# Graph attention: chunks of eight edge slots in rounds of four, with the old state copied into place by ScalarE

## The chip, the cores and the metric
The kernel runs on one core of a Trainium2 chip. The metric is the time of one execution on the device in microseconds. The engines are TensorE (PE), VectorE (DVE), ScalarE (ACT), GpSimd (POOL) and SyncE (SP); each follows its own list of instructions and waits for the others by semaphores.

## The reference
A graph of 3125 nodes with 64 features each and 103125 edges (50000 random pairs in both directions and one loop per node, sorted by destination). Two residual blocks follow each other: `x = x + L0(relu(layernorm(x)))`, three GIN layers with edge weights, and `x = x + L1(relu(layernorm(x)))`, three graph attention (GAT) layers. The change touches the GAT layers alone. Each has 8 heads and computes, for every node, a softmax over its incoming edges (and itself) and the weighted sum of the neighbours' rows:

```python
xw = (x @ W).reshape(n_nodes, H, C)
al_s = einsum('nhc,hc->nh', xw, a_src); al_d = einsum('nhc,hc->nh', xw, a_dst)
logits = leaky_relu(al_s[src] + al_d[dst], 0.2)
m = segment_max(logits, dst)
e = exp(logits - m[dst])
out = segment_sum((e / segment_sum(e, dst)[dst])[:, :, None] * xw[src], dst)
x = silu(batchnorm(out + bias + x @ adj_w + adj_b))
```

The outputs of the three layers are 256, 256 and 128 wide.

## The kernel before
**Preparation.** The nodes are ranked by their number of incoming edges, largest first, and split into 26 tiles (T) of 128 nodes, one node on each partition; the last tile holds no node. In the GIN stage `list_tile` writes lists of edges to HBM (`ell_d`): for each tile as many chunks as its largest degree needs, a chunk holding SLOTS = 4 source indices for each of the 128 nodes and, as a fifth number, the chunk's tile. Nodes with fewer edges get indices of padding rows. The number of chunks is rounded up to whole rounds of RING = 6 (`rounds`, L1471).

**A GAT layer.** TensorE multiplies the features by the weights, with the two attention vectors folded in, so that each node has a row of `width` = 264 numbers (136 in layer 2): 8 heads of c = 32 (16) features and the head's source logit in place c. POOL scatters these rows to a table in HBM (L487). Then POOL, in a loop of `rounds` (`chunk_gathers`), gathers for each chunk one row per partition and slot, by one indirect DMA per slot (L483): 128 rows of 264 numbers into one of six buffers `rows[u]`. Before a chunk it takes one unit of the semaphore `rows_free`; after every third chunk it waits for the next list (`known_list`), since ScalarE loads lists for LISTED = 3 chunks at a time (L755).

**VectorE** keeps a running maximum `m_all`, the rows' sums `sums` (with the sum of the weights in place c of each head) and the destination logits `sd` for all nodes in `acc`, and handles each chunk in two steps. `weigh` (L1544) waits for the chunk's rows, copies the old maximum into slot 4 of `lrel` (L1549), adds the logits (L1550), applies the leaky relu (L1551), takes the new maximum over the four slots and the old one (L1552) and subtracts it (L1553). ScalarE then takes the exponentials twice, once into PSUM (`exp_ps`, L791) and once into place c of each row (L792). `fold` (L1556) multiplies the old sums by the exponential of the old maximum's difference (`shrink`, L1560), the rows by their weights (L1562), adds the slots in two halvings (L1568) and adds the result to the sums (L1571). The loop weighs chunk u + 1 before it folds chunk u, so the exponentials of a chunk are taken while VectorE still folds the one before. `link` makes an instruction signal its end and the next one wait for it.

```python
dve.wait_ge(exp_done, u + 1)
weigh((u + 1) % RING, after, turn + (u + 1) // RING)
fold(u, now)
```

After the loop come the reciprocal of the weights' sums (L1595), the means, batch normalisation and silu, which end the layer; the next layer's rows are made from them. In layer l, ScalarE also evacuates the residual product `x @ adj_w` (L783) before it starts on the exponentials.

Of the kernel before, what the change touches and what calls it, by code (L numbers as in the profile page):

```python
# [30 lines left out]
P = 128  # L31
# [4 lines left out]
HEADS = 8  # L36
TILES = -(-N // P)
T = TILES + 1
# [18 lines left out]
LRELU_SLOPE = 0.2  # L57
# [60 lines left out]
def take(eng, sem, n=1):  # L118

    eng.wait_ge(sem, n)  # L120
    eng.sem_inc(sem, -n)  # L121


def program(nc, a, out, debug):
# [18 lines left out]
    with ExitStack() as ctx:  # L143
        def sb(name, shape, dt=F32):
            return ctx.enter_context(nc.sbuf_tensor(name, shape, dt))

        def sem(name):
            return ctx.enter_context(nc.semaphore(name))
# [91 lines left out]
        ell = [ell_list[u // LISTED][:, u % LISTED * CHUNK:(u % LISTED + 1) * CHUNK] for u in range(RING)]  # L240
        rows_all = sb("rows_all", [P, RING * SLOTS * max(gat_row)])
        rows = [rows_all[:, u * SLOTS * max(gat_row):(u + 1) * SLOTS * max(gat_row)] for u in range(RING)]
        zero_row, junk_a = rows_all[0:1, 0:NP + 1 + P], rows_all[:, 0:NP]
# [51 lines left out]
        T_ps = [banks[:, 2 + u, :] for u in range(2)]  # L295
        exp_ps = [banks[:, (0, 1, 7)[u % 3], u // 3 * 64:u // 3 * 64 + (SLOTS + 1) * HEADS].rearrange("p (r h) -> p r h", h=HEADS) for u in range(RING)]
        shrink = [exp_ps[u][:, SLOTS, :] for u in range(RING)]
        twin_ps = banks[:, 7, 0:P]
# [25 lines left out]
        ell_wrapped = sem("ell_wrapped")  # L324
        rows_free = sem("rows_free")
        rows_landed = [sem(f"rows_landed{u}") for u in range(RING)]
        tile_known = sem("tile_known")
        res_made, res_copied = ([sem(f"{n}{u}") for u in range(2)] for n in ("res_made", "res_copied"))
# [149 lines left out]
        def _(pool):  # L478
# [117 lines left out]
            def known_list(n):  # L596
                take(pool, ell_landed[n], 16)
                pool.sem_inc(tile_known, 1)

            def chunk_gathers(layer, table, width):  # L600
                with pool.Fori(0, rounds) as it:
                    for u in range(RING):
                        take(pool, rows_free)
                        for r in range(SLOTS):
                            gather(rows[u][:, r * width:(r + 1) * width], table, ell[u][:, r:r + 1])\
                                .then_inc(rows_landed[u], 16)
                        if u % LISTED == LISTED - 1:
                            known_list((u + 1) // LISTED % LISTS)

# [29 lines left out]
        def _(act):  # L639
# [122 lines left out]
            act.dma_start(ell_d[:, bass.ds(rounds * RING, RING), :], ell_d[:, 0:RING, :]).then_inc(ell_wrapped, 16)  # L762

            strip = 0
            for l in range(3):
                width, c = gat_row[l], head[l]


# [16 lines left out]

                s.activation(shrink[RING - 1], zero_t[:, 0:HEADS], ACT.Exp)
# [236 lines left out]
        def _(dve):  # L1023
# [6 lines left out]

            signal(rows_free, RING - LAG)
            for u in range(PAIR):
# [440 lines left out]

            tile_reg = [dve.alloc_register(f"tile_of_chunk{n}") for n in range(AHEAD + 1)]

            def load_tile(u):

                if u % LISTED == 0:
                    take(dve, tile_known)
                dve.reg_load(tile_reg[u % (AHEAD + 1)], ell[u][0:1, TILE_AT:TILE_AT + 1])  # L1480

            def chunk_tile(u):
                return dve.snap(tile_reg[u % (AHEAD + 1)], min_val=0, max_val=T - 1)

# [34 lines left out]
            for l in range(3):  # L1519
# [22 lines left out]
                row_h = [rows[u][:, 0:SLOTS * width].rearrange("p (r h q) -> p r h q", h=HEADS, q=c + 1) for u in range(RING)]  # L1542

                def weigh(u, tile, turn):  # L1544

                    dve.wait_ge(rows_landed[u], (turn + rounds * l + 1) * GROUP)
                    signal(ticks["dve"])
                    now = bass.ds(tile, 1)
                    v.tensor_copy(lrel[:, SLOTS, :], plane(m_all[:, now, :]))  # L1549
                    link(v.tensor_tensor(score[:, :, :], row_h[u][:, :, :, c], sd[:, now, :].to_broadcast([P, SLOTS, HEADS]), ALU.add))  # L1550
                    link(v.scalar_tensor_tensor(lrel[:, 0:SLOTS, :], score[:, :, :], LRELU_SLOPE, score[:, :, :], ALU.mult, ALU.max))  # L1551
                    link(v.tensor_reduce(plane(m_all[:, now, :]), lrel[:, :, :].rearrange("p r h -> p h r"), AX.X, ALU.max))  # L1552
                    v.tensor_tensor(ex_in[:, :, :], lrel[:, :, :], m_all[:, now, :].to_broadcast([P, SLOTS + 1, HEADS]), ALU.subtract)\  # L1553
                        .then_inc(exp_in, 1)

                def fold(u, tile):  # L1556

                    at = sums_h[:, bass.ds(tile, 1), :, :].rearrange("p a h q -> p (a h) q")
# [12 lines left out]
                    link(v.tensor_tensor(at, at, rows[u][:, 0:width], ALU.add))  # L1571

                def one_round(turn, last):

                    now = chunk_tile(0)
                    for u in range(RING):
                        if u + 1 < RING or not last:
                            after = chunk_tile((u + 1) % RING)
                            dve.wait_ge(exp_done, u + 1)
# [6 lines left out]
                if l == 0:  # L1586
                    for u in range(AHEAD):
                        load_tile(u)
                weigh(0, chunk_tile(0), 0)
                link.reset()  # L1590
                with dve.Fori(0, rounds - 1) as it:
                    one_round(it, False)
                one_round(rounds - 1, True)

                link(v.reciprocal(den[:, :, :], sums_h[:, :, :, c]))  # L1595
# [72 lines left out]
```

## Time and profile before
| what | value |
|---|---|
| median of three runs | 4765.21 us (4764.09 to 4768.43) |
| the profiled execution | 4758.95 us |
| its span, from the first to the last instruction | 4757.4 us |
| VectorE busy | 3122.5 us (66%), 8320 instructions |
| POOL busy | 2816.3 us (59%), 2943 instructions |
| ScalarE busy | 594.8 us (13%) |
| TensorE busy | 798.5 us (17%) |
| gathers of rows (L483, rows_all) | 2664, 2551.9 us busy, 958 ns each |

A busy time counts the engine's compute and, for POOL, the making of an indirect DMA's descriptors; waiting and register work are not in it. "Idle before" is the time in which the engine stood in front of an instruction, and the arrow names what ended it. "POOLq" or "ACTq" in such a place is the engine's own queue, at a wait for a semaphore. The gather of a layer's rows is one stretch of some 1120 us, and there are three.

### The profile page before, as it was taken

Reading aid. Unit: us, or ns where it says so; the run is one execution under the profiler, and the core shown is the slowest. Engines: PE = TensorE matmul, PEld = TensorE weight load, DVE = VectorE, ACT = ScalarE, POOL = GpSimd, SP = SyncE. Lnnn points to the kernel's source line nnn. Section 1 sums busy time; section 2 is a strip of 40 time slices with the busy share of each in tenths; the row PEclk is TensorE's granted clock in tenths of the full one; section 3 lists DMA queues with packets and bytes.
Section 4 is the critical chain, followed back from the end, with each engine's and each line's share of the span. In section 5 each row is a group of like instructions: output and inputs, shape, how many; then the busy total and the mean of one; then the engine's idle time right before and its main releaser. Section 6 shows DMA issues by size and latency. Waiting matters only on the chain. (4 is left out here: it accounts for less than half of the span.)

```text
span 4757.4 us, 42229 instructions
## 1 busy us (share of the span) xinstructions
PE 798.5 (17%) x8458; PEld 598.3 (13%) x8458; DVE 3122.5 (66%) x8320; ACT 594.8 (13%) x1962; POOL 2816.3 (59%) x2943
## 2 busy tenths in 40 slices
PE   0666786423000000001500000000050000000002
PEld 0555554311000000001300000000040000000002
DVE  5888651345787877787387777777735555555553
ACT  2222140012000000001300000000030000000001
POOL 3000020237777777775577777777737777777774
PEclk9776798756555555555855555555575555555555
DMA  3222277303344333343233333433302222222220
GB/s 73 93 92 94 120 314 223 129 21 100 108 108 108 108 107 107 107 108 84 70 106 107 107 107 107 107 107 107 107 30 56 56 56 56 56 56 56 56 56 25
DMA packets 183527, 451.41 MB, mean 95 GB/s; under 512 B 99993, under 2 KB 102236, under 8 KB 178631
## 3 DMA queue, kind: packets, MB, share of 16 engines
q0 software_dynamic: 122928, 318.15, 25.3%
q1 hardware_dynamic: 15672, 127.30, 7.1%
q10 hardware_dynamic: 44784, 4.00, 0.7%
q8 instruction: 97, 1.59, 0.1%
q14 instruction: 46, 0.38, 0.0%
HBM read 392.10 MB, written 57.56 MB: 95 GB/s over the span
## 5 line engine op out<-in xcount | busy, mean ns | idle before, releaser
L483 POOL DMA_INDIRECT rows_all<-gat_tab,ell_list x2664 | 2551.9, 958 | 817.8 <-issue 743.1
L1568 DVE TENSOR_TENSOR rows_all<-rows_all 128x528 f32<-128x528 f32 (+3 forms) x1332 | 675.0, 507 | 45.8
L1549 DVE COPY lrel<-acc 128x8 f32 x666 | 141.2, 212 | 848.7 <-DMA rows_all<-gat_tab,ell_list 831.1
L1562 DVE TENSOR_TENSOR rows_all<-rows_all,banks 128x1024 f32<-128x1024 f32 (+1 forms) x666 | 689.5, 1035 | 0.1
L1007 PE MATMUL banks<-ident,x_st 128*128 128x128 f32 x260 | 55.8, 299 | 3383.1 <-PEq L121 3382.9
L791 ACT ACTIVATE banks<-ex_in 128x40 f32<-128x40 f32 x666 | 138.3, 208 | 3083.8 <-ACTq L121 3083.8
L1007 PEld LDWEIGHTS banks<-ident,x_st 128*128 128x128 f32 x260 | 42.4, 205 | 3387.8 <-issue 3387.5
L483 POOL DMA_INDIRECT edges<-sw_d,edge_pick x28 | 32.3, 1154 | 410.8 <-POOLq L121 398.8
L1571 DVE TENSOR_TENSOR acc<-acc,rows_all 128x264 f32 (+1 forms) x666 | 258.8, 389 | 23.0
L1560 DVE TENSOR_TENSOR acc<-acc,banks 128x264 f32 (+1 forms) x666 | 254.0, 381 | 0.4
L865 PE MATMUL banks<-rows_all 128*128 128x52 bf16 x4992 | 189.5, 204 | 149.2 <-PEq L121 144.1
L865 PEld LDWEIGHTS banks<-rows_all 128*128 128x128 bf16 x4992 | 178.7, 108 | 174.2 <-issue 172.7
L487 POOL DMA_INDIRECT gat_tab<-row_st,row_node x78 | 77.9, 999 | 184.9 <-POOLq L121 101.7
L1267 DVE TENSOR_TENSOR rows_all<-rows_all,w_two 128x832 bf16<-128x832 bf16 x312 | 165.3, 585 | 0.0
L1552 DVE TENSOR_REDUCE acc<-lrel 128x40 f32 x666 | 148.7, 223 | 22.7
L792 ACT ACTIVATE rows_all<-ex_in 128x32 f32<-128x32 f32 x666 | 161.0, 242 | 0.0
L1553 DVE TENSOR_TENSOR ex_in<-lrel,acc 128x40 f32<-128x40 f32 x666 | 136.5, 205 | 22.8
L1550 DVE TENSOR_TENSOR score<-rows_all,acc 128x32 f32<-128x32 f32 x666 | 145.3, 218 | 0.0
L1551 DVE SCALAR_TENSOR_TENSOR lrel<-score 128x32 f32<-128x32 f32 x666 | 128.1, 192 | 23.8 <-DVE score L1550 0.2
L483 POOL DMA_INDIRECT pair<-sw_d,pick_i x27 | 32.0, 1185 | 186.4 <-POOLq L121 180.3
L1264 DVE TENSOR_TENSOR rows_all<-lane,hi_two 128x2048 bf16<-128x2048 bf16 x104 | 126.8, 1219 | 0.0
L487 POOL DMA_INDIRECT rec_d<-rec,rank_i x26 | 25.2, 970 | 148.8 <-POOLq L121 141.2
(272 smaller groups left out, 1976.0 us busy)
## 6 DMA issues: line engine op xcount, KB each, us to landing
rows_all<-gat_tab,ell_list POOLq DMA_INDIRECT x2664, 2.8
x_t<-adj_d SPq DMA_DIRECT2D x11, 3328.0 KB
y_t<-adj_d SPq DMA_DIRECT2D x11, 3328.0 KB, 11.1
adj_d<-x_t SPq DMA_DIRECT2D x7, 3328.0 KB, 10.3
adj_d<-y_t SPq DMA_DIRECT2D x6, 3328.0 KB, 10.1
ell_list<-ell_d ACTq DMA_DIRECT2D x224, 7.5 KB, 1.8
acc<-key_d SPq DMA_DIRECT2D x1, 1664.0 KB, 6.5
acc<-vec_d SPq DMA_DIRECT2D x1, 1664.0 KB, 21.8
```

The source lines that it names most:

```text
L483: return g.indirect_dma_start(out=dst, out_offset=None, in_=table, in_offset=bass.IndirectOffsetOnAxis(ap=idx, axis=0))
L791: s.activation(exp_ps[u], ex_in[:, :, :], ACT.Exp).then_inc(rows_free, 1)
L792: s.activation(rows[u][:, 0:SLOTS * width].rearrange("p (r h q) -> p r h q", h=HEADS, q=c + 1)[:, :, :, c], ex_in[:, 0:SLOTS, :], ACT.Exp) ...
L865: last = t.matmul(part_ps[n][:, q, :], hi_hot[n][:, q, :], lo_w[n][k][:, q, :], start=(k == 0), stop=(k == WEIGHT_PARTS - 1))
L1267: last = v.tensor_tensor(pairs(lo_w[n][k]), pairs(lo_hot[n]), each(w_two[u][k], PAIR * T), ALU.mult)
L1549: v.tensor_copy(lrel[:, SLOTS, :], plane(m_all[:, now, :]))
L1550: link(v.tensor_tensor(score[:, :, :], row_h[u][:, :, :, c], sd[:, now, :].to_broadcast([P, SLOTS, HEADS]), ALU.add))
L1552: link(v.tensor_reduce(plane(m_all[:, now, :]), lrel[:, :, :].rearrange("p r h -> p h r"), AX.X, ALU.max))
L1560: v.tensor_tensor(at, at, shrink[u].unsqueeze(2).to_broadcast([P, HEADS, c + 1]), ALU.mult)
L1562: made = link.mark(v.tensor_tensor(msg, msg, exp_ps[u][:, 0:SLOTS, :].unsqueeze(3).to_broadcast([P, SLOTS, HEADS, c]), ALU.mult))
L1568: link(v.tensor_tensor(low, low, high, ALU.add))
L1571: link(v.tensor_tensor(at, at, rows[u][:, 0:width], ALU.add))
```

## The change
Chunks hold SLOTS = 8 source indices per node and rounds are of RING = 4 chunks. Lists are loaded one chunk at a time, and POOL waits for the next list after every chunk. POOL starts each layer with credit for all four buffers.

A buffer `rows[u]` has a ninth slot. ScalarE copies the tile's old sums into it (`copy_sums`) and the old maximum into `lrel` (`copy_max`), both for the next chunk, and writes ones into place c of each row's heads (the second exponential is gone). For that it reads each chunk's tile number into a register of its own (`load_tile`), and at the start of a layer it fills both before VectorE begins (`state_ready`, `primed`). The exponentials go to one PSUM buffer `exp_ps` of 9 x 8.

VectorE has six operations a chunk: four in `weigh` (the copy is gone), one multiplication of all nine slots by their weights into PSUM (`msg_ps`, five banks), and one reduction over the nine slots, read with a stride of `width`, straight into `sums`. `fold` of a chunk follows `weigh` of the same chunk: no chunk is weighed ahead. After the loop VectorE waits for ScalarE's last copy (`all_summed`).

```diff
-SLOTS = 4
+SLOTS = 8
-RING = 6
+RING = 4
-LISTED = 3
+LISTED = 1
-LAG = 2
-AHEAD = 2
...
+        msg_ps = banks[:, 0:5, :].rearrange("p b n -> p (b n)")
+        exp_ps = banks[:, 5, 0:(SLOTS + 1) * HEADS].rearrange("p (r h) -> p r h", h=HEADS)
...
                         for r in range(SLOTS):
                             gather(rows[u][:, r * width:(r + 1) * width], table, ell[u][:, r:r + 1])\
                                 .then_inc(rows_landed[u], 16)
-                        if u % LISTED == LISTED - 1:
-                            known_list((u + 1) // LISTED % LISTS)
+                        known_list((u + 1) % RING)
...
+            def load_tile(u):
+                take(act, tile_known)
+                act.reg_load(tile_reg, ell[u][0:1, TILE_AT:TILE_AT + 1])
...
+                def copy_max():
+                    return s.activation(lrel[:, SLOTS, :], plane(tiles[:, next_tile(), width:width + HEADS]), ACT.Copy)
+
+                def copy_sums(u):
+                    return s.activation(old[u], plane(tiles[:, next_tile(), 0:width]), ACT.Copy)
...
+                take(act, state_ready)
+                copy_max()
+                copy_sums(0).then_inc(primed, 1)
                 with act.Fori(0, rounds) as it:
                     for u in range(RING):
+                        load_tile((u + 1) % RING)
                         take(act, exp_in)
-                        s.activation(exp_ps[u], ex_in[:, :, :], ACT.Exp).then_inc(rows_free, 1)
-                        s.activation(rows[u][:, 0:SLOTS * width].rearrange("p (r h q) -> p r h q", h=HEADS, q=c + 1)[:, :, :, c],
-                                     ex_in[:, 0:SLOTS, :], ACT.Exp).then_inc(exp_done, 1)
-                        if u % LISTED == LISTED - 1:
-                            load_list(u // LISTED, (it + 1) * RING)
+                        copy_max()
+                        s.activation(weight_of[u], unit, ACT.Copy)
+                        s.activation(exp_ps, ex_in[:, :, :], ACT.Exp).then_inc(exp_done, 1)
+                        load_list(u, (it + 1) * RING)
+                        take(act, sums_made)
+                        copy_sums((u + 1) % RING).then_inc(rows_free, 1)
+                act.sem_inc(all_summed, 1)
...
-            signal(rows_free, RING - LAG)
+            signal(rows_free, RING)
...
-                    v.tensor_copy(lrel[:, SLOTS, :], plane(m_all[:, now, :]))
...
-                    v.tensor_tensor(at, at, shrink[u].unsqueeze(2).to_broadcast([P, HEADS, c + 1]), ALU.mult)
-                    msg = row_h[u][:, :, :, 0:c]
-                    made = link.mark(v.tensor_tensor(msg, msg, exp_ps[u][:, 0:SLOTS, :].unsqueeze(3).to_broadcast([P, SLOTS, HEADS, c]), ALU.mult))
-                    load_tile((u + AHEAD) % RING)
-                    link.wait(made)
-                    half = SLOTS // 2
-                    while half:
-                        low, high = rows[u][:, 0:half * width], rows[u][:, half * width:2 * half * width]
-                        link(v.tensor_tensor(low, low, high, ALU.add))
-                        half //= 2
-                    at = tile_of(sums, tile)
-                    link(v.tensor_tensor(at, at, rows[u][:, 0:width], ALU.add))
...
+                        made = link.mark(v.tensor_tensor(msg_h, row_slots[u], exp_ps.unsqueeze(3).to_broadcast([P, SLOTS + 1, HEADS, c + 1]), ALU.mult))
+                        load_tile((u + 1) % RING)
+                        link.wait(made)
+                        v.tensor_reduce(tile_of(sums, tile), by_slot, AX.X, ALU.add).then_inc(sums_made, 1)
...
                     for u in range(RING):
-                        if u + 1 < RING or not last:
-                            after = chunk_tile((u + 1) % RING)
-                            dve.wait_ge(exp_done, u + 1)
-                            weigh((u + 1) % RING, after, turn + (u + 1) // RING)
-                        fold(u, now)
-                        now = after
+                        fold(u, weigh(u))
...
+                take(dve, all_summed)
```

## Rows read from the trace of the kernel before

**Rows 1.** Who waited for whom: us in total, times, longest us.

```profile
DVE lrel L1549 <- DMA rows_all<-gat_tab,ell_list: 831.1, 651, 10.6
POOL rows_all L483 <- issue: 743.1, 2439, 0.3
...
POOL rows_all L483 <- POOLq L121: 74.1, 223, 2.4
```

**Rows 2.** Gather stretches, layers 0 to 2: length, busy PE, PEld, DVE, ACT, POOL.

```profile
1110.40:2231.46 1121.06, 6.61 (x15) 2.17 (x14) 887.51 (x2203) 91.67 (x453) 850.83 (x888) 0.50 0.40 108
2332.09:3459.42 1127.33, 15.52 (x40) 7.15 (x38) 885.66 (x2203) 93.58 (x455) 857.15 (x888) 0.51 0.40 107
3560.39:4674.59 1114.20, 4.62 (x13) 2.10 (x11) 617.85 (x2205) 88.56 (x448) 843.88 (x888) 0.50 0.25 56
```

**Rows 3.** Timeline, the gathers of x_res: start us, us, engine, line.

```profile
1009.91 0.98 POOL L483 DMA_INDIRECT x_res<-x_d,node_i  x1 [4.21 <-issue]
...
1041.16 0.94 POOL L483 DMA_INDIRECT x_res<-x_d,node_i  x1 [0.30 <-issue]
...
1043.46 1.89 DVE L1153 TENSOR_REDUCE ln_a<-x_res 128x26 f32<-128x1664 f32 x1 [38.28 <-DMA x_res<-x_d,node_i]
```

**Rows 4.** Timeline, POOL: the first and the last gather of over 1.0 us.

```profile
1155.50 1.15 POOL L483 DMA_INDIRECT rows_all<-gat_tab,ell_list  x1 [0.30 <-issue]
...
4608.49 1.07 POOL L483 DMA_INDIRECT rows_all<-gat_tab,ell_list  x1 [0.30 <-issue]
```

**Rows 5.** Timeline, VectorE, ScalarE and POOL in a chunk of layer 0.

```profile
1697.15 0.17 DVE L1549 COPY lrel<-acc 128x8 f32 x1 [0.99 <-DMA rows_all<-gat_tab,ell_list]
...
1698.01 0.20 DVE L1553 TENSOR_TENSOR ex_in<-lrel,acc 128x40 f32<-128x40 f32 x1
...
1698.33 0.21 ACT L791 ACTIVATE banks<-ex_in 128x40 f32<-128x40 f32 x1 [4.80 <-ACTq L121]
1698.48 0.24 ACT L792 ACTIVATE rows_all<-ex_in 128x32 f32<-128x32 f32 x1
...
1699.72 1.18 DVE L1568 TENSOR_TENSOR rows_all<-rows_all 128x528 f32<-128x528 f32 x2
1700.11 1.15 POOL L483 DMA_INDIRECT rows_all<-gat_tab,ell_list  x1 [0.30 <-issue]
1700.93 0.43 DVE L1571 TENSOR_TENSOR acc<-acc,rows_all 128x264 f32 x1
```

**Rows 6.** Groups of VectorE's instructions by form: busy us, mean ns, idle before.

```profile
L1562 DVE TENSOR_TENSOR rows_all<-rows_all,banks 128x1024 f32<-128x1024 f32 x444 | 538.6, 1213 | 0.0
L1568 DVE TENSOR_TENSOR rows_all<-rows_all 128x528 f32<-128x528 f32 x444 | 314.4, 708 | 15.2
L1568 DVE TENSOR_TENSOR rows_all<-rows_all 128x264 f32<-128x264 f32 x444 | 196.0, 441 | 15.4
L1571 DVE TENSOR_TENSOR acc<-acc,rows_all 128x264 f32 x444 | 192.3, 433 | 15.4
...
L1562 DVE TENSOR_TENSOR rows_all<-rows_all,banks 128x512 f32<-128x512 f32 x222 | 150.9, 680 | 0.1
L1552 DVE TENSOR_REDUCE acc<-lrel 128x40 f32 x666 | 148.7, 223 | 22.7
...
L1153 DVE TENSOR_REDUCE ln_a<-x_res 128x26 f32<-128x1664 f32 x2 | 3.8, 1886 | 38.4 <-DMA x_res<-x_d,node_i 38.3
```

**Rows 7.** Groups of ScalarE's instructions by form: the 272 wide copy from PSUM.

```profile
L774 ACT ACTIVATE row_st<-banks 128x272 f32<-128x272 f32 x52 | 20.4, 395 | 48.5 <-ACTq L121 42.3 <-DMA gat_tab<-row_st,row_node 5.6
```

**Rows 8.** DMA issues: line, count, KB each, us to landing.

```profile
ell_list<-ell_d ACTq DMA_DIRECT2D x224, 7.5 KB, 1.8
```

**Rows 9.** Timeline, the end of the gathers and of the sums in layer 0.

```profile
2230.51 0.95 POOL L483 DMA_INDIRECT rows_all<-gat_tab,ell_list  x1 [0.30 <-issue]
...
2233.54 0.17 DVE L1549 COPY lrel<-acc 128x8 f32 x1 [0.87 <-DMA rows_all<-gat_tab,ell_list]
...
2241.38 1.45 DVE L1595 RECIPROCAL den<-acc 128x208 f32<-128x208 f32 x1 [0.24 <-DVEq L114]
```

More of the change, by code:

```diff
@@ L240, in program @@
         ell = [ell_list[u // LISTED][:, u % LISTED * CHUNK:(u % LISTED + 1) * CHUNK] for u in range(RING)]
-        rows_all = sb("rows_all", [P, RING * SLOTS * max(gat_row)])
-        rows = [rows_all[:, u * SLOTS * max(gat_row):(u + 1) * SLOTS * max(gat_row)] for u in range(RING)]
+        rows_all = sb("rows_all", [P, RING * (SLOTS + 1) * max(gat_row)])
+        rows = [rows_all[:, u * (SLOTS + 1) * max(gat_row):(u + 1) * (SLOTS + 1) * max(gat_row)] for u in range(RING)]
         zero_row, junk_a = rows_all[0:1, 0:NP + 1 + P], rows_all[:, 0:NP]
@@ L766, in _ @@
                 width, c = gat_row[l], head[l]
+                tiles = acc[:, 0:T * (width + 2 * HEADS)].rearrange("p (t w) -> p t w", w=width + 2 * HEADS)
+                old = [rows[u][:, SLOTS * width:(SLOTS + 1) * width] for u in range(RING)]
+                weight_of = [rows[u][:, 0:SLOTS * width].rearrange("p (r h q) -> p r h q", h=HEADS, q=c + 1)[:, :, :, c] for u in range(RING)]
+                unit = ones[:, 0:SLOTS * HEADS].rearrange("p (r h) -> p r h", h=HEADS)
+                def copy_max():
+                    return s.activation(lrel[:, SLOTS, :], plane(tiles[:, next_tile(), width:width + HEADS]), ACT.Copy)
+                def copy_sums(u):
+                    return s.activation(old[u], plane(tiles[:, next_tile(), 0:width]), ACT.Copy)
                 def keep_rows(step, u, turn):
@@ L1472, in _ @@
             link.reset()
-            tile_reg = [dve.alloc_register(f"tile_of_chunk{n}") for n in range(AHEAD + 1)]
+            tile_reg = [dve.alloc_register(f"tile_of_chunk{u}") for u in range(RING)]
             def load_tile(u):
-                if u % LISTED == 0:
-                    take(dve, tile_known)
-                dve.reg_load(tile_reg[u % (AHEAD + 1)], ell[u][0:1, TILE_AT:TILE_AT + 1])
+                dve.reg_load(tile_reg[u], ell[u][0:1, TILE_AT:TILE_AT + 1])
             def chunk_tile(u):
-                return dve.snap(tile_reg[u % (AHEAD + 1)], min_val=0, max_val=T - 1)
+                return dve.snap(tile_reg[u], min_val=0, max_val=T - 1)
             def in_turn(first, second):
@@ L1540, in _ @@
                 link(v.scalar_tensor_tensor(m_all[:, :, :], m_all[:, :, :], LRELU_SLOPE, m_all[:, :, :], ALU.mult, ALU.max))
-                link.reset()
[L1542 to L1548, printed above, removed]
-                    v.tensor_copy(lrel[:, SLOTS, :], plane(m_all[:, now, :]))
[L1550 to L1554, printed above, removed]
@@ L1573, in one_round @@
-                def one_round(turn, last):
-                    now = chunk_tile(0)
-                    for u in range(RING):
-                        if u + 1 < RING or not last:
-                            after = chunk_tile((u + 1) % RING)
-                            dve.wait_ge(exp_done, u + 1)
-                            weigh((u + 1) % RING, after, turn + (u + 1) // RING)
-                        fold(u, now)
-                        now = after
+                signal(state_ready)
+                row_h = [rows[u][:, 0:SLOTS * width].rearrange("p (r h q) -> p r h q", h=HEADS, q=c + 1) for u in range(RING)]
@@ new lines, in _, with weigh, fold @@
+                row_slots = [rows[u][:, 0:(SLOTS + 1) * width].rearrange("p (r h q) -> p r h q", h=HEADS, q=c + 1) for u in range(RING)]
+                msg_h = msg_ps[:, 0:(SLOTS + 1) * width].rearrange("p (r h q) -> p r h q", h=HEADS, q=c + 1)
+                by_slot = msg_ps[:, 0:(SLOTS + 1) * width].rearrange("p (r w) -> p w r", w=width)
+                take(dve, primed)
+                if l == 0:
+                    load_tile(0)
+                link.reset()
+                with dve.Fori(0, rounds) as it:
+                    def weigh(u):
+                        dve.wait_ge(rows_landed[u], (it + rounds * l + 1) * GROUP)
+                        signal(ticks["dve"])
+                        tile = chunk_tile(u)
+                        now = bass.ds(tile, 1)
+                        link(v.tensor_tensor(score[:, :, :], row_h[u][:, :, :, c], sd[:, now, :].to_broadcast([P, SLOTS, HEADS]), ALU.add))
+                        link(v.scalar_tensor_tensor(lrel[:, 0:SLOTS, :], score[:, :, :], LRELU_SLOPE, score[:, :, :], ALU.mult, ALU.max))
+                        link(v.tensor_reduce(plane(m_all[:, now, :]), lrel[:, :, :].rearrange("p r h -> p h r"), AX.X, ALU.max))
+                        v.tensor_tensor(ex_in[:, :, :], lrel[:, :, :], m_all[:, now, :].to_broadcast([P, SLOTS + 1, HEADS]), ALU.subtract)\
+                            .then_inc(exp_in, 1)
+                        return tile
+                    def fold(u, tile):
+                        dve.wait_ge(exp_done, u + 1)
+                        made = link.mark(v.tensor_tensor(msg_h, row_slots[u], exp_ps.unsqueeze(3).to_broadcast([P, SLOTS + 1, HEADS, c + 1]), ALU.mult))
+                        load_tile((u + 1) % RING)
+                        link.wait(made)
+                        v.tensor_reduce(tile_of(sums, tile), by_slot, AX.X, ALU.add).then_inc(sums_made, 1)
+                    for u in range(RING):
+                        fold(u, weigh(u))
@@ L1583, in one_round @@
                     link.reset()
                     signal(exp_done, -RING)
[L1586 to L1593, printed above, removed]
+                take(dve, all_summed)
                 link(v.reciprocal(den[:, :, :], sums_h[:, :, :, c]))
```

13 lines of the change are left out of this document (7 added, 6 removed).

## The prediction

> **What bounds the kernel now.** I read the table of waits first [rows 1]. VectorE waits 831 us in total in front of L1549, the first operation of a chunk, for gathered rows to land; POOL, in front of the gathers, waits for nothing but its own issue gap. The 223 times a semaphore stood there cost 74.1 us together, 0.33 each, the same 0.30 that stands in front of every gather, and never more than 2.4. So the gathers run back to back and VectorE follows them.
>
> Next the table of stretches, one from the first to the last gather of each layer [rows 2]. The three sum to 3362.6 us of a span of 4757.4, each holds 888 gathers, and POOL's time per gather is 1121.06/888 = 1.262, 1127.33/888 = 1.270 and 1114.20/888 = 1.255 us. Layer 2 moves 56 GB/s and layers 0 and 1 move 108, at nearly the same pace: it is a price per instruction, not per byte. The same price stands where VectorE does nothing at all: the gathers of x_res, with rows of 64 numbers, go from 1009.91 to 1041.16 in 25 periods of 1.25 us while VectorE idles for 38 us [rows 3]. So the attention costs (gathers) x 1.25 us and a little more, and what counts is how many gathers there are.
>
> **How many there are.** A chunk holds SLOTS edges of each of the 128 nodes of a tile, one gather per slot, and a tile needs its largest degree divided by SLOTS, rounded up. The inputs of the reference are fixed; the largest degrees of the 25 tiles that hold nodes, in sorted order, are 58 43 41 40 38 38 37 36 36 35 34 34 33 32 32 31 31 30 29 28 28 27 26 24 21. By four these give 219 chunks, rounded up to rounds of six 222, so 888 gathers a layer, which is the count in [rows 2]. By eight they give 116 chunks, 29 full rounds of four, so 928 gathers a layer: 40 more, because rounding to eight wastes more slots.
>
> **The change part by part.**
> Gathers: 120 more in all. At the quiet pace a layer takes 927 x 1.25 + 0.95 = 1159.7 us, three 3479.1, against 3362.6: +116.5. At the present pace it is 3362.6 x 928/888 = 3514.1: +151.5.
>
> Which pace? The excess over 1.25 has a place. Counted over the whole timeline, 165 of the 2664 gathers took more than 1.0 us, and every one ran beside L1568 or L1571, the adds of the slots, which read two SBUF operands; the first and the last of them are in [rows 4], and the gather at 1700.11, which took 1.15, lies over the adds at 1699.72 and 1700.93 [rows 5]. The new kernel has none of these adds: the multiply reads one SBUF operand and one in PSUM, the sum reads PSUM alone. I take the quiet pace and keep the other as the upper end. The Trainium skill, SBUF — State Buffer (section "SBUF: two separate sides"), says that a VectorE instruction with two SBUF inputs and a GpSimd instruction that reads SBUF exclude each other for the whole instruction. By that rule the small operations of a chunk would block gathers too, and most adds would. The trace agrees only in part: 493 of the 658 gathers that I counted beside the adds stayed at 1.0 or less. By the rule the sum is +116.5, without it +151.5.
>
> VectorE, which must stay under 8 x 1.25 = 10.0 us a chunk to remain hidden (layers 0 and 1, width 264):
> Weighing took 1.06 us, from the start of L1549 at 1697.15 to the end of L1553 at 1698.21 [rows 5]. The copy, 0.17 and partly overlapped, goes to ScalarE, and the four that stay grow by 32 elements each, at 1.04 ns (worked out below) 0.13 in all: about 1.06.
> The wait for the exponentials was hidden by weighing the next chunk before folding; now it stands open. ScalarE started 0.12 after the subtract ended [rows 5]; three instructions follow, two of them 0.15 behind each other as now and the last some 0.25 long: 0.7, and with the signal back some 0.8.
> The multiply covers 9 x 264 = 2376 elements. L1562 took 1213 ns for 1024 and 680 for 512 [rows 6]: 1.04 ns each and 0.15 fixed, 2.62 us. That its output now goes to PSUM no row shows. By L1568's step from 264 to 528 elements, 267 ns, it is 1.01 each, 2.4 us; by the whole of its short form, 441 ns for 264, it is 1.67 each, 4.0 us. I take 2.62, the nearest row.
> The sum over nine slots reads 2376 elements in strides. The one large reduction, L1153, took 1886 ns for 1664, 1.13 each; L1552, small and strided, 223 ns for 40, 5.6 each with its fixed part [rows 6]. Ends 2.5 us (at the multiply's 1.04) and 13.3; I take 2.69, by the row of like size.
> With up to 0.5 for waits and register loads this is 7.8 us, so 2.2 us of slack a chunk. In layer 2 (1224 elements) it is 5.3. With the multiply at its upper end a chunk takes 9.2 and stays hidden; with the sum at 13.3 it takes 18.4, and VectorE sets the pace. Removed are L1560, the two forms of L1568 (708 and 441 ns), L1571 (433) [rows 6] and half the weighings; all of that lay behind the gathers, so it gives nothing beyond their quiet pace.
>
> ScalarE: three copies a chunk, at L792's 0.24 [rows 5] or L774's 0.40 for 272 elements [rows 7], about 0.9 us beside 4.8 us of idle time a chunk [rows 5]: nothing, except that two of them stand in the open wait above. If that cover were gone they would add 0.9 x 116 x 3 = 313 us. Behind ScalarE's wait for the sums are queued the next exponentials and list loads; the sums are ready long before the next chunk has landed.
>
> Lists: 116 loads a layer, one for each chunk, in place of 74. A load lands in 1.8 us [rows 8]; it is asked for behind a chunk's exponentials and its chunk is gathered three chunks, 30 us, later. POOL now waits for a list at each chunk instead of each third; such waits cost no more than the issue gap [rows 1]. The credit of POOL is four chunks of eight, 40 us of gathers, against 20. If this cover went, each chunk would show the load's 1.8 us, 116 x 3 x 1.8 = 626 us.
>
> Ends of the layers: from the start of the last gather of layer 0 at 2230.51 to the reciprocal at 2241.38 it is 10.87 us, with 3.03 until VectorE starts and then two folds [rows 9]. New: 3.03, then 1.06 + 0.8 + 2.62 + 2.69 + about 1.3 (ScalarE's last copy and its signal) = 11.5. That is +0.6 in layers 0 and 1 and, with half the width but the same signals, about +0.4 in layer 2: +1.6. The first chunk lands 5 us later in each layer, which VectorE's slack takes back.
>
> **Sum.** +116.5 + 1.6 = +118. The profiled execution took 4758.95 us (span 4757.4), so 4877; the median of the three runs, 4765.21, is 6 us above it, so the forecast is 4883.
>
> **Rivals.**
> Same pace as before, the excess staying with other VectorE work: +151.5 + 1.6 = +153, 4918. For: layer 1 is slower than layer 0 with the same instructions. Against: not one long gather away from the adds.
> VectorE becomes the bound: it decides above 10.0 us a chunk, that is if the strided sum costs over 2.1 ns an element. At twice L1153's price (5.4 us) a chunk takes 10.5: 0.5 x 116 x 2 layers = +116 more, about 5000; at the upper end of 13.3 it would be 8.4 x 116 x 2 = +1949. For: strided reading of PSUM is in no row. Against: L1562's broadcast reading of PSUM pays 1.04.
> Not slower: the gathers themselves get cheaper with a quieter VectorE. The place is the issue of each gather on POOL; to pay for 120 more it must fall to 3362.6/2784 = 1.208 us. Against: 1.25 with VectorE idle [rows 3] is already the floor, so the price would have to come from what no row shows. At 1.208 the time is 4765; below, faster.
> The change doesn't raise the count: 888 gathers a layer at the quiet pace are 3 x (887 x 1.25 + 0.95) = 3329 us, 33 less than now, 4733. Against: the arithmetic that gives 928 gives 888 for the kernel before, which the trace confirms; under 1% and counted with the not slower.
>
> **Chances.** Forecast 61%, same pace 24% (with what lies between the two), VectorE bound 8%, POOL held by lists or credit 3%, not slower 4%. The range 4866 to 4930 takes in the first two, with 17 us below the forecast and 12 above the second for the executions' own spread and for the list-building stage, whose edits (half as many chunks written per block) I cost at nothing because it issues as many transfers as before. A measurement here tells 0.2%, some 10 us, from no change: slower 96%, same 2%, faster 2%.
>
> **What would show it.** 928 gathers in each layer, with starts 1.25 us apart; layers 0 to 2 alike at about 1160 us; few gathers over 1.0 us; VectorE still waiting for the gathers at each chunk, about 2 us in layers 0 and 1 and over 4 in layer 2; the multiply and the sum near 2.6 us each. Wrong would be idle time on POOL in front of a chunk's first gather that ends with ScalarE's credit (VectorE bound) or with a list's landing, or starts under 1.24 us apart.

## The result and the profile after

The changed kernel takes 4883.55 us (median of 8 runs, 4881.01 to 4884.47) against 4766.42 (8 runs, 4760.72 to 4769.26): a ratio of 1.0247, interval 1.0235 to 1.0258, slower. The forecast was 4883. Its profiled execution took 4871.68 us, with a span of 4870.1, which is 112.7 more than the span of before.

The waits of the changed kernel (us in total, times, longest us; lines are those of the changed file: L482 is the gather, L1582 the first operation of a chunk, L1592 the multiplication):

```profile
DVE score L1582 <- DMA rows_all<-gat_tab,ell_list: 1187.1, 345, 15.3
POOL rows_all L482 <- issue: 742.3, 2437, 0.3
...
DVE banks L1592 <- ACT banks L816: 271.9, 348, 1.1
...
POOL rows_all L482 <- POOLq L119: 111.8, 347, 2.4
```

As in [rows 1], POOL stands in front of the gathers for nothing but the issue gap, and 347 waits for a semaphore cost 0.32 each, and never more than 2.4. VectorE waits 1187 us for rows, more than before, since it has less to do. The new wait is that of L1592 for ScalarE, 0.78 us a chunk.

The gather stretches of the three layers (length, then busy time of PE, PEld, DVE, ACT and POOL, each with its instructions, then granted clock, the DMA engines' busy share and GB/s), which answer to [rows 2]:

```profile
1106.11:2265.55 1159.44, 6.58 (x15) 2.16 (x14) 721.60 (x690) 116.88 (x473) 877.13 (x928) 0.50 0.41 109
2365.62:3525.10 1159.48, 15.79 (x41) 7.27 (x39) 721.53 (x690) 118.74 (x475) 877.16 (x928) 0.51 0.41 109
3626.22:4784.53 1158.31, 4.00 (x12) 1.88 (x10) 446.04 (x690) 101.44 (x468) 875.81 (x928) 0.50 0.25 56
```

Each holds 928 gathers, and the three sum to 3477.2 against 3362.6: +114.6, where the span grew by 112.7. Per gather that is 1.249, 1.249 and 1.248 us, where [rows 2] gave 1.262, 1.270 and 1.255. Counted over the whole timeline, no gather took over 1.0 us; 165 had. The rest of the program cancels within its spread: the first gather starts 4.3 us earlier than before, the pieces between the layers differ by 0.6 and 0.2, and the end of the program by 2.8.

VectorE's two large operations by form (busy us, mean ns of one, idle before), which answer to [rows 6]:

```profile
L1592 DVE TENSOR_TENSOR banks<-rows_all,banks 128x2376 f32<-128x2376 f32 x232 | 612.1, 2638 | 180.0 <-ACT banks L816 180.0
L1595 DVE TENSOR_REDUCE acc<-banks 128x2376 f32 x232 | 610.9, 2633 | 32.1
L1592 DVE TENSOR_TENSOR banks<-rows_all,banks 128x1224 f32<-128x1224 f32 x116 | 166.8, 1438 | 92.0 <-ACT banks L816 92.0
L1595 DVE TENSOR_REDUCE acc<-banks 128x1224 f32 x116 | 166.2, 1433 | 15.9
```

The multiplication into PSUM costs 1.11 ns an element in the long form and the strided sum the same: neither the output in PSUM nor the stride of a whole row is dearer than the rows of like size.

One chunk of layer 0 in the timeline (start us, us, engine, line), beside [rows 5]:

```profile
1702.49 2.63 DVE L1595 TENSOR_REDUCE acc<-banks 128x2376 f32 x1
...
1705.34 0.42 ACT L785 ACTIVATE rows_all<-acc 128x264 f32 x1 [5.65 <-ACTq L119]
...
1707.76 0.27 DVE L1582 TENSOR_TENSOR score<-rows_all,acc 128x64 f32<-128x64 f32 x1 [2.64 <-DMA rows_all<-gat_tab,ell_list]
...
1708.75 0.23 DVE L1585 TENSOR_TENSOR ex_in<-lrel,acc 128x72 f32<-128x72 f32 x1
1709.19 0.21 ACT L782 ACTIVATE lrel<-acc 128x8 f32 x1 [3.43 <-ACTq L119]
1709.31 0.30 ACT L815 ACTIVATE rows_all<-ones 128x64 f32<-128x64 f32 x1
...
1709.45 0.27 ACT L816 ACTIVATE banks<-ex_in 128x72 f32<-128x72 f32 x1
...
1709.76 2.64 DVE L1592 TENSOR_TENSOR banks<-rows_all,banks 128x2376 f32<-128x2376 f32 x1 [0.78 <-ACT banks L816]
```

VectorE ends a chunk's sum at 1705.12 and waits 2.64 us for the next chunk's rows; ScalarE copies the sums in that time. From the end of the subtraction (1708.98) to the multiplication (1709.76) it is 0.78 us, with the three ScalarE instructions in it.

The end of layer 0, beside [rows 9]:

```profile
2264.60 0.95 POOL L482 DMA_INDIRECT rows_all<-gat_tab,ell_list  x1 [0.30 <-issue]
...
2267.53 0.27 DVE L1582 TENSOR_TENSOR score<-rows_all,acc 128x64 f32<-128x64 f32 x1 [2.61 <-DMA rows_all<-gat_tab,ell_list]
...
2272.30 2.63 DVE L1595 TENSOR_REDUCE acc<-banks 128x2376 f32 x1
2275.15 0.42 ACT L785 ACTIVATE rows_all<-acc 128x264 f32 x1 [5.65 <-ACTq L119]
2275.46 1.45 DVE L1603 RECIPROCAL den<-acc 128x208 f32<-128x208 f32 x1 [0.52 <-DVEq L119]
```

From the start of the last gather to the reciprocal it is 10.86 us, against 10.87.

### The profile page after: what moved, and what is told of

The parts are those of the page before. It is cut to its first block and busy times, and to the rows that moved or that the text cites. A ratio compares the mean times of both kernels' runs of the same rounds, so it can differ in the third digit from the quotient of the medians.

```text
span 4870.1 us, 36779 instructions
## 1 busy us (share of the span) xinstructions
PE 792.3 (16%) x8458; PEld 593.9 (12%) x8458; DVE 2615.4 (54%) x3748; ACT 659.8 (14%) x2028; POOL 2894.9 (59%) x3063
## 5 line engine op out<-in xcount | busy, mean ns | idle before, releaser
L482 POOL DMA_INDIRECT rows_all<-gat_tab,ell_list x2784 | 2630.1, 945 | 854.2 <-issue 742.3
L1592 DVE TENSOR_TENSOR banks<-rows_all,banks 128x2376 f32<-128x2376 f32 (+1 forms) x348 | 778.8, 2238 | 271.9 <-ACT banks L816 271.9
L1595 DVE TENSOR_REDUCE acc<-banks 128x2376 f32 (+1 forms) x348 | 777.1, 2233 | 48.0
L1582 DVE TENSOR_TENSOR score<-rows_all,acc 128x64 f32<-128x64 f32 x348 | 92.1, 265 | 1209.8 <-DMA rows_all<-gat_tab,ell_list 1187.1
L785 ACT ACTIVATE rows_all<-acc 128x264 f32 (+1 forms) x351 | 135.9, 387 | 1689.0 <-ACTq L119 1689.0
L482 POOL DMA_INDIRECT edges<-sw_d,edge_pick x28 | 32.3, 1154 | 411.2 <-POOLq L119 399.1
L482 POOL DMA_INDIRECT pair<-sw_d,pick_i x27 | 32.2, 1193 | 185.0 <-POOLq L119 178.9
L1584 DVE TENSOR_REDUCE acc<-lrel 128x72 f32 x348 | 97.5, 280 | 53.9 <-DVE lrel L1583 8.2
L899 PE MATMUL banks<-x_t,h_in 128*64 128x256 f32 x676 | 106.5, 444 | 0.0
L899 PE MATMUL banks<-y_t,h_in 128*64 128x256 f32 x676 | 104.8, 438 | 0.0
L815 ACT ACTIVATE rows_all<-ones 128x64 f32<-128x64 f32 x348 | 103.8, 298 | 0.0
L816 ACT ACTIVATE banks<-ex_in 128x72 f32<-128x72 f32 x348 | 93.8, 270 | 0.0
L1585 DVE TENSOR_TENSOR ex_in<-lrel,acc 128x72 f32<-128x72 f32 x348 | 81.9, 235 | 12.0
## 6 DMA issues: line engine op xcount, KB each, us to landing
x_t<-adj_d SPq DMA_DIRECT2D x11, 3328.0 KB, 11.5
y_t<-adj_d SPq DMA_DIRECT2D x11, 3328.0 KB, 10.8
adj_d<-x_t SPq DMA_DIRECT2D x7, 3328.0 KB, 10.0
adj_d<-y_t SPq DMA_DIRECT2D x6, 3328.0 KB, 10.3
```

Source lines behind the costliest of these rows:

```text
L482: return g.indirect_dma_start(out=dst, out_offset=None, in_=table, in_offset=bass.IndirectOffsetOnAxis(ap=idx, axis=0))
L785: return s.activation(old[u], plane(tiles[:, next_tile(), 0:width]), ACT.Copy)
L815: s.activation(weight_of[u], unit, ACT.Copy)
L899: last = t.matmul(agg_ps[bank][low:low + D, :], h[:, r, :], adj[u][:, r * WIDE:(r + 1) * WIDE], start=(r == 1), stop=(r >= T - 2), tile_po ...
L1592: made = link.mark(v.tensor_tensor(msg_h, row_slots[u], exp_ps.unsqueeze(3).to_broadcast([P, SLOTS + 1, HEADS, c + 1]), ALU.mult))
L1595: v.tensor_reduce(tile_of(sums, tile), by_slot, AX.X, ALU.add).then_inc(sums_made, 1)
```

## Experiments

Medians, with the kernel before run on the same chip in the same job:

| kernel | us | before | ratio, interval | gathers a layer |
|---|---|---|---|---|
| e1, half the gathers | 3678.40 (1 run) | 4754.67 | | 464 |
| e2, three adds back | 4900.70 | 4754.67 | 1.0307 (1.0290 to 1.0325) | 928 |
| e3, before with the sum in PSUM | 4723.67 | 4754.67 | 0.9936 (0.9919 to 0.9953) | 888 |
| e4, that in rounds of ten | 4698.13 | 4754.67 | 0.9887 (0.9871 to 0.9904) | 880 |
| e5, the change with four slots | 4701.05 | 4765.15 | 0.9866 (0.9849 to 0.9882) | 880 |
| e6, three adds with one operand in PSUM | 4886.61 | 4765.15 | 1.0253 (1.0236 to 1.0270) | 928 |
| e7, half the partitions | 4758.92 (1 run) | 4765.15 | | 928 |

The theory: the attention costs its count of gathers times 1.25 us, and the old adds of two SBUF operands lengthened some gathers. The rivals: VectorE's chain, now without a chunk weighed ahead, is the bound; or the old excess belonged to the loop and its lists.

**e1: is VectorE hidden, and by how much?** The changed kernel with half of the gathers left out (the slots that are not gathered stay at zero):

```diff
-        GROUP = 16 * SLOTS
+        GROUP = 16 * SLOTS // 2
...
-                        for r in range(SLOTS):
+                        for r in range(SLOTS // 2):
...
+            link(v.memset(rows_all[:, :], 0.0))
```

> The changed kernel, with only the first four of each chunk's eight slots gathered (the other four keep zeros written once, so half the edges are left out); VectorE and ScalarE do all they did. It shows VectorE's own pace, which 928 gathers hide. Theory (the gathers set the pace of the changed kernel, VectorE has slack): 464 gathers need 580 us a layer, so VectorE now sets the pace in layers 0 and 1, at 1.06 + 0.78 + 2.64 + 2.63 + 0.25 = 7.4 us a chunk, 116 x 7.4 = 854 us a layer; layer 2 takes about 580. Sum 2290 against 3477 us, so about 3700 us in all, and POOL waits for ScalarE's credit in front of chunks. Rival (VectorE's chain already was the bound, near 10 us a chunk): the time stays above 4800.

Its gather stretches, and a chunk's cycle in its timeline (L1583 is the first operation of a chunk, L1593 the multiplication here):

```profile
1103.49:1939.26 835.77, 6.59 (x15) 2.16 (x14) 697.09 (x678) 114.59 (x464) 438.43 (x464) 0.51 0.29 76
2053.73:2897.24 843.51, 15.51 (x40) 7.14 (x38) 697.13 (x678) 116.49 (x466) 438.53 (x464) 0.51 0.28 75
3013.24:3592.63 579.39, 4.66 (x13) 2.09 (x11) 438.89 (x689) 101.25 (x467) 438.33 (x464) 0.51 0.23 57
```

```profile
1501.83 0.26 DVE L1583 TENSOR_TENSOR score<-rows_all,acc 128x64 f32<-128x64 f32 x1
...
1503.33 0.94 POOL L482 DMA_INDIRECT rows_all<-gat_tab,ell_list  x1 [2.63 <-POOLq L119]
...
1503.82 2.64 DVE L1593 TENSOR_TENSOR banks<-rows_all,banks 128x2376 f32<-128x2376 f32 x1 [0.78 <-ACT banks L816]
...
1509.14 0.25 DVE L1583 TENSOR_TENSOR score<-rows_all,acc 128x64 f32<-128x64 f32 x1
```

Layers 0 and 1 fall to 836 and 844 us, and a chunk takes VectorE 1509.14 - 1501.83 = 7.31 us. POOL now waits 2.63 us in front of a chunk for ScalarE's credit, which it doesn't in the changed kernel. Layer 2 stays with the gathers, 579 us for 464, 1.25 each. So VectorE had 2.7 us of room in each chunk of 10.0, and the rival falls: it put the time above 4800, the theory at about 3700, and it is 3678.

**e2 and e6: do adds of two SBUF operands lengthen gathers?** Both put three adds behind each chunk's sum in the changed kernel; they differ in where the second operand lies (`extra` is a buffer of its own in SBUF, `extra_ps` one in PSUM):

```diff
                         v.tensor_reduce(tile_of(sums, tile), by_slot, AX.X, ALU.add).then_inc(sums_made, 1)
+                        for half in (2, 1, 1):
+                            low, high = extra[:, 0:half * width], extra[:, half * width:2 * half * width]      # e2
+                            low, high = extra[:, 0:half * width], extra_ps[:, 0:half * width]                  # e6
+                            link(v.tensor_tensor(low, low, high, ALU.add))
```

> The changed kernel with three adds of two SBUF operands (528, 264 and 264 numbers, as the kernel before had them, 136 wide in layer 2) on a buffer of their own behind each chunk's sum. VectorE goes from 7.4 to about 9.0 us a chunk, still under the gathers' 10.0. Theory (these adds lengthen the gathers that run beside them): some of the gathers, about 85 of 2784, take over 1.0 us again, mean 945 ns becomes about 951, and the time grows by about 18 us to 4901, half of the kernel before's excess since there are half as many sets. Rival (the excess came from something else in the old loop): no gather over 1.0 us, mean 945 ns, 4884 us.

> The run that put three adds behind each chunk's sum, with the second operand of each add in PSUM in place of SBUF; lengths and place stay. Theory (it is the two SBUF operands that lengthen gathers): no gather over 1.0 us or a handful, mean 945 ns, gather stretches 1159.5 us in layers 0 and 1, about 20 us less in all than with both operands in SBUF. Rival (any VectorE work of that length at that place, or a fuller VectorE, lengthens them): over 100 gathers above 1.0 us again, stretches of 1167 to 1169 us.

The gather stretches of e2, and then two of its gathers, each with the add beside it:

```profile
1112.23:2279.67 1167.44, 6.61 (x15) 2.16 (x14) 890.99 (x1033) 116.87 (x473) 885.06 (x928) 0.50 0.40 108
2383.03:3552.31 1169.28, 15.49 (x40) 7.14 (x38) 891.34 (x1033) 118.70 (x475) 886.94 (x928) 0.51 0.40 108
3656.52:4816.90 1160.38, 4.68 (x13) 2.09 (x11) 557.38 (x1035) 101.59 (x468) 877.87 (x928) 0.50 0.22 56
```

```profile
1131.03 0.94 POOL L483 DMA_INDIRECT rows_all<-gat_tab,ell_list  x1 [0.30 <-issue]
1131.39 0.70 DVE L1600 TENSOR_TENSOR extra<-extra 128x528 f32<-128x528 f32 x1
...
1132.13 0.43 DVE L1600 TENSOR_TENSOR extra<-extra 128x264 f32<-128x264 f32 x1
1132.27 1.11 POOL L483 DMA_INDIRECT rows_all<-gat_tab,ell_list  x1 [0.30 <-issue]
```

The stretches of e6:

```profile
1114.06:2276.42 1162.36, 6.79 (x16) 2.17 (x14) 889.60 (x1033) 117.04 (x473) 879.80 (x928) 0.50 0.41 108
2379.80:3542.37 1162.57, 15.49 (x40) 7.14 (x38) 889.88 (x1033) 118.71 (x475) 879.96 (x928) 0.51 0.41 108
3646.29:4807.17 1160.88, 5.04 (x14) 2.28 (x12) 554.69 (x1035) 101.60 (x468) 878.19 (x928) 0.50 0.26 56
```

The gathers of layer 0 in e2 and then in e6 (duration in ns: least, median and most; then the first and the last start), each with the gathers of x_res [rows 3] of the same execution:

```profile
L483 POOL DMA_INDIRECT rows_all<-gat_tab,ell_list x928: 942/946/1152, 1112.2 to 2278.7; - x186
...
L483 POOL DMA_INDIRECT x_res<-x_d,node_i x26: 940/944/977, 1011.5 to 1042.7; - x26
```

```profile
L483 POOL DMA_INDIRECT rows_all<-gat_tab,ell_list x928: 945/949/991, 1114.1 to 2275.5; - x186
...
L483 POOL DMA_INDIRECT x_res<-x_d,node_i x26: 943/947/978, 1013.2 to 1044.5; - x26
```

VectorE is as busy in the one as in the other (890.99 and 889.60 us in layer 0). With both operands in SBUF, 119 gathers of the 2784 took over 1.0 us, counted over the timeline, 118 of them beside the adds. With one operand in PSUM there is 1, of 1.01 us. The sum of e2's stretches is 3497.1, 19.9 above the changed kernel's, where 18 was expected; I had expected 85 long gathers. The sum of e6's is 3485.8, 8.6 above, but without long gathers: 8.6 us over 2784 gathers is 3 ns for each. The adds don't make these 3 ns: the gathers of x_res, which end before the first add begins, are 3 ns longer in e6 too (947 against 944), and so are the gathers of e5 (median 949 in layer 0), which has none of these adds. They belong to those two executions; what makes them stays open. The medians agree: 1.0253 of before for e6 is the changed kernel's 1.0247 within its interval, and e2 at 1.0307 lies above both.

The timeline also shows which gathers pay. The gather at 1131.03 had begun before the add at 1131.39 and took 0.94 us. The one at 1132.27 began while the add of 1132.13 to 1132.56 was running, and it ended at 1133.38, 0.82 after that add. Of the 644 gathers of e2 beside the adds, 178 began at least 0.04 us into an add and 0.14 us or more before its end: each of them ended 0.81 to 0.82 us after the add. The other 466 took 0.96 us at most. In the kernel before it is 273 gathers, which ended 0.81 to 0.83 us after their add, and what they took beyond 0.945 us adds up to 33.5 us, nearly the whole excess of its stretches. The one gather of 1.01 us in e6, and the one of e2 away from the adds, fit as well, for they began while VectorE's small subtraction, which reads two SBUF operands, was running; here is that of e6:

```profile
4049.23 0.23 DVE L1589 TENSOR_TENSOR ex_in<-lrel,acc 128x72 f32<-128x72 f32 x1
4049.28 1.01 POOL L483 DMA_INDIRECT rows_all<-gat_tab,ell_list  x1 [0.31 <-issue]
```

**e3: the old order without the adds.** The kernel before with its weighing ahead and 888 gathers, but with the products in PSUM and one sum over five slots:

```diff
+        msg_ps = banks[:, 2:5, :].rearrange("p b n -> p (b n)")
...
-                                     ex_in[:, 0:SLOTS, :], ACT.Exp).then_inc(exp_done, 1)
+                                     ones[:, 0:SLOTS * HEADS].rearrange("p (r h) -> p r h", h=HEADS), ACT.Copy).then_inc(exp_done, 1)
...
-                    v.tensor_tensor(at, at, shrink[u].unsqueeze(2).to_broadcast([P, HEADS, c + 1]), ALU.mult)
-                    msg = row_h[u][:, :, :, 0:c]
-                    made = link.mark(v.tensor_tensor(msg, msg, exp_ps[u][:, 0:SLOTS, :].unsqueeze(3).to_broadcast([P, SLOTS, HEADS, c]), ALU.mult))
+                    v.tensor_tensor(msg_h[:, SLOTS, :, :], at, shrink[u].unsqueeze(2).to_broadcast([P, HEADS, c + 1]), ALU.mult)
+                    made = link.mark(v.tensor_tensor(msg_h[:, 0:SLOTS, :, :], row_h[u], exp_ps[u][:, 0:SLOTS, :].unsqueeze(3).to_broadcast([P, SLOTS, HEADS, c + 1]), ALU.mult))
...
-                    while half:
-                        low, high = rows[u][:, 0:half * width], rows[u][:, half * width:2 * half * width]
-                        link(v.tensor_tensor(low, low, high, ALU.add))
-                        half //= 2
-                    at = tile_of(sums, tile)
-                    link(v.tensor_tensor(at, at, rows[u][:, 0:width], ALU.add))
+                    link(v.tensor_reduce(tile_of(sums, tile), by_slot, AX.X, ALU.add))
```

> The kernel before with its order, four slots and 888 gathers a layer kept, but the weighted rows and the old sums written to PSUM and summed by one reduction over five slots, so that the two halving adds and the last add are gone (ScalarE writes ones in place of the second exponential). VectorE needs about 4.5 us a chunk, under the gathers' 5.0. Theory (adds lengthen gathers): gathers 1.25 us apart, 3 x 1109.7 = 3329 us against 3363, so 4766 - 33 = 4733 us, and no gather over 1.0 us. Rival (the pace is that of the loop with lists of three chunks): 4766 us, long gathers stay.

```profile
1113.72:2223.60 1109.88, 6.67 (x15) 2.17 (x14) 884.83 (x1765) 91.73 (x453) 839.60 (x888) 0.51 0.40 109
2325.25:3435.11 1109.86, 15.51 (x40) 7.13 (x38) 884.43 (x1765) 93.45 (x455) 839.60 (x888) 0.51 0.40 109
3536.94:4645.15 1108.21, 3.43 (x10) 1.54 (x9) 587.17 (x1765) 87.88 (x447) 837.89 (x888) 0.50 0.22 56
```

Three stretches of 3328.0 us, 34.6 under [rows 2] with the same 888 gathers, the same order and the same lists of three chunks; the median falls by 31.0, where 33 was expected. No gather took over 1.0 us. So the excess went with the adds, and not with the loop's order or its lists.

**e4: the count alone.** The same as e3 with rounds that pad 219 chunks to 220 (and a tile register for each of the ten chunks, and places in PSUM for their exponentials):

```diff
-RING = 6
+RING = 10
-LISTED = 3
+LISTED = 5
```

> The kernel of the run before this one (sums in PSUM, four slots) with rounds of ten chunks and lists of five: 219 chunks round up to 220, so 880 gathers a layer in place of 888. Theory (the attention costs the count of gathers times 1.25 us): 3 x 1099.7 = 3299 us, so 4766 - 63 = 4703 us, 30 below its neighbour. Rival (the time goes by chunks, or by rounds and list loads): the same as its neighbour within 5 us, or 10 us less (220 against 222 chunks gives under 1%).

```profile
1110.51:2210.17 1099.66, 6.59 (x15) 2.16 (x14) 875.59 (x1748) 90.73 (x449) 831.90 (x880) 0.50 0.40 109
2310.28:3410.01 1099.73, 15.39 (x40) 7.10 (x38) 878.51 (x1749) 92.52 (x451) 831.95 (x880) 0.51 0.40 109
3511.37:4609.63 1098.26, 4.77 (x14) 2.17 (x12) 581.86 (x1749) 87.76 (x444) 830.40 (x880) 0.50 0.22 56
```

The stretches sum to 3297.7, 30.3 under e3's, for 24 gathers less: 1.26 each. The medians differ by 25.5. The time follows the count; by chunks (220 against 222) it would have changed by 0.9% of the stretches as well, so e4 alone doesn't separate the two, but the change itself does: it has half the chunks and takes longer.

**e5: the change with four slots.**

```diff
-SLOTS = 8
+SLOTS = 4
...
-        rows_all = sb("rows_all", [P, RING * (SLOTS + 1) * max(gat_row)])
+        rows_all = sb("rows_all", [P, 36 * max(gat_row)])
```

The second edit keeps the size of the buffer.

> The changed kernel with chunks of four slots again, all else as changed (rounds of four, no chunk weighed ahead, ScalarE's copies): 219 chunks round up to 220, 880 gathers a layer. From the run with half the gathers a chunk of nine summed slots takes VectorE 7.3 us; five slots save 2.64 + 2.63 - 1.52 - 1.48 = 2.3 and the smaller weighing 0.1, so about 4.9, just under the gathers' 5.0. Theory (the change costs only by its count of gathers): 3 x 1099.7 us, the same as the four-slot kernel with rounds of ten, 4700 us, 67 below the kernel before. Rival (not weighing ahead and the wait for the exponentials cost time by themselves): VectorE sets the pace at over 5.2 us a chunk, layers 0 and 1 above 1144 us, 4790 us or more.

```profile
1114.42:2216.70 1102.28, 6.59 (x15) 2.16 (x14) 844.73 (x1313) 197.28 (x888) 834.34 (x880) 0.50 0.42 108
2315.30:3423.20 1107.90, 15.50 (x40) 7.14 (x38) 847.22 (x1313) 199.19 (x890) 834.52 (x880) 0.51 0.42 108
3522.05:4622.97 1100.92, 3.88 (x12) 1.75 (x10) 561.75 (x1314) 170.68 (x883) 832.78 (x880) 0.50 0.26 56
```

The new operations in the new order, with 880 gathers, run as fast as e4's: 0.9866 of before. (The three stretches sum to 3311.1, 13.4 above e4's; some 8 of that are the 3 ns a gather of this execution, seen above, and the rest is the wait below.) The one part of the edit that this run undoes, eight slots for four, is the whole loss. Layer 1 is 5 to 7 us longer than the others for a reason that its POOL timeline shows:

```profile
2315.30 0.99 POOL L482 DMA_INDIRECT rows_all<-gat_tab,ell_list  x1 [2.40 <-POOLq L119]
...
2334.17 0.95 POOL L482 DMA_INDIRECT rows_all<-gat_tab,ell_list  x1 [0.30 <-issue]
2340.81 0.95 POOL L482 DMA_INDIRECT rows_all<-gat_tab,ell_list  x1 [5.69 <-POOLq L119]
```

The credit of four chunks of four lasts 16 gathers, 20 us, and then POOL stands 5.69 us. ScalarE had to finish the strips of the residual product `x @ adj_w` first: by its timeline the last of them ended at 2331.49, the first chunk's sums were copied at 2340.02, and POOL went on at 2340.81. With eight slots the credit lasts 40 us, and there was no such wait.

**e7: what the price of a gather is made of.**

```diff
-                            gather(rows[u][:, r * width:(r + 1) * width], table, ell[u][:, r:r + 1])
+                            gather(rows[u][0:P // 2, r * width:(r + 1) * width], table, ell[u][0:P // 2, r:r + 1])
```

> The changed kernel with every gather fetching rows for the first 64 partitions alone (half the nodes are left out), so with the same number of gathers and half the rows and bytes. If the price is one per instruction, the gathers stay 1.25 us apart and the time stays at 4884. If it goes by rows, a gather takes 0.95/2 + 0.30 = 0.78 us, eight take 6.2, VectorE's 7.3 us a chunk sets the pace in layers 0 and 1 (847 us) and the gathers in layer 2 (722 us), and the time is about 4884 - 312 - 312 - 437 = 3820 us.

```profile
L482 POOL DMA_INDIRECT rows_all<-gat_tab,ell_list x2784 | 2505.0, 900 | 855.4 <-issue 743.5 <-POOLq L119 111.9
```

64 rows take 900 ns and 128 take 945 (2630.1 us over 2784 gathers). If the price is a straight line through these two points, which no third point shows, it is an estimated 0.7 ns a row, and the other 0.855 us and the gap of 0.30 are the instruction's. The time is 4758.92 us, where a price per instruction gave 4884 and a price per row 3820: the first held but for 0.045 us a gather, 125 us in all.

## Why the prediction was right

- **The bound.** POOL's issue of gathers sets the pace before and after; e1 shows the price of 1.25 from the other side, by taking gathers away until VectorE is the bound.
- **The count.** 928 gathers a layer, 2784 in all, as worked out from the degrees. At 1.25 us the 120 more are +150. e5 has 144 gathers less than the change (-180 us at 1.25), and its median, each set against its own kernel before, is lower by 3.8% of before (0.9866 against 1.0247), 182 us. By the stretches it is 166 us (3477.2 against 3311.1): the 180, less the 8 us of e5's 3 ns a gather and the 5.4 of its wait.
- **The pace.** The step most open to doubt was to take the quiet pace and not that of before: +116.5 against +151.5. It measured +114.6, with not one long gather. That the adds were the cause was read from coincidence in one trace; e2, e6 and e3 show it by putting them in and taking them out. The rival of an unchanged pace, 4918, is out.
- **The last microsecond.** That the median, 4883.55, came within 1 us of the forecast is luck: the stretches grew by 2 us less than forecast, the spans of the two profiled executions differ by 112.7 us and the medians by 117.1, and the 8 runs of the kernel before alone lie up to 8.5 us apart.
- **VectorE's slack.** Forecast 7.8 us a chunk (its terms add up to 7.67), measured 7.31: weighing 1.22 (1707.76 to 1708.98) against 1.06, multiplication 2.64 against 2.62, sum 2.63 against 2.69, the open wait 0.78 against 0.8. Too large was the 0.5 for waits and register loads. The waits of 2 and of over 4 us that were to show it are 2.64 in layer 0 and 4.94 at the end of layer 2.
- **The ends of the layers.** Forecast +1.6 in all, measured 0.0 in layer 0 (10.86 against 10.87) and 0.1 in each of the others. The term of 1.3 us for ScalarE's last copy and signal was mis-sized: the reciprocal starts 0.53 after the sum ends (2272.30 + 2.63 to 2275.46), and beside the copy. It is about 1.4 us of 118.
- **Lists and credit.** No wait of POOL beyond the issue gap, as said; e5 shows what the credit is worth when it is half as long.
- **The shared port.** The Trainium skill, SBUF — State Buffer (section "SBUF: two separate sides"), names a VectorE instruction with two SBUF inputs as one that excludes a GpSimd instruction reading SBUF, for the whole instruction of whichever starts first. The traces agree on VectorE's side: a gather that starts while an add is running, with 0.14 us or more of it still to go, ends 0.81 to 0.83 us after that add, in all 178 cases of e2 and all 273 of the kernel before. They don't agree on the gather's side: in the kernel before, adds of 264 numbers that began within 0.03 us of a gather's start took 469 ns on average and 493 at most, against 433 for the rest, so the gather kept them out for 0.06 us and not for its 0.945.
- **Where the prediction misread the trace.** It took 493 gathers of 1.0 us or less, of 658 beside the adds, as a sign against that rule. (The 658 are those beside nothing but adds; 1185 ran beside adds at all.) The 493 were short since they had begun before the add or with it, or so near its end that little of it was left. The small operations with two SBUF inputs do lengthen gathers, as the prediction said that they would by the rule, but by little, since they are short: the longest gather of the changed kernel, 994 ns, lies over the subtraction L1585. The forecast didn't depend on this.

The change is two edits of opposite sign: eight slots cost 40 gathers a layer, about 150 us, and the sum in PSUM gives back about 35. Either e4 or e5 keeps the second without the first and is faster than both kernels, by a small step: 1.1 and 1.3% below the one before, with intervals clear of 1.

## What to carry to other kernels

Where an engine issues transfers back to back at a fixed price each, count the transfers that a change makes before anything else; here coarser chunks meant more padding slots, and fewer, larger VectorE operations were worth nothing because VectorE already waited. And look at what the freed engine did to the bound one: the gain that was there came from moving sums off two-operand SBUF adds, so each edit of a bundle is worth running by itself.

## What the runs showed of the hardware

- An indirect gather of 128 rows costs POOL 0.945 us and 0.30 of gap, of 64 rows 0.900 and the same gap, whether a row has 264 numbers or 136.
- An add of 528 numbers in fp32 with both operands in SBUF took VectorE 699 ns (e2) and with one in PSUM 695 (e6). It is the gathers that pay, and only those that begin 0.04 us or more into such an add, with 0.14 us or more of it still to run: each ends 0.81 to 0.83 us after the add, up to 0.2 us late in layer 0 of e2 (1152 ns against a median of 946) and 0.5 in layer 1 (1469 ns). A gather that begins before the add takes its usual 0.94 to 0.96 us.
- A multiplication from SBUF and PSUM into PSUM and a reduction over nine slots read at a stride of a row (1056 bytes) cost the same: 2638 and 2633 ns for 2376 elements, 1438 and 1433 for 1224. From these two lengths an estimate is 1.04 ns an element and 0.16 us fixed for either.
